# Weight transposes taken apart, the last group's fills in halves, and high parts first in the key and query products

## The chip, the cores and the metric

The kernel runs on one core of one Trainium2 chip. The metric is the device time of one launch in microseconds (us).

## What is computed

For 32 sequences of 64 tokens with 512 channels the kernel computes a cross-attention layer and a feed-forward layer, each with a layer norm ahead of it and a residual sum behind it, all in float32:

```python
x = x + _L0_xattn_ref(_layernorm(x), ctx_4096, ctx_4096, Wq, bq, Wk, bk, Wv, bv, interference, amp, Wo, bo)
x = x + _L0_ffn_ref(_layernorm(x), W, b, A, B, gate_w, gate_b)

# _L0_xattn_ref, 16 heads, dk = 8, M = 4 channels for each
def proj(x, W, bias):
    y = (x @ W.T + bias).reshape(b, s, H, dk, M)
    return jnp.transpose(y, (0, 2, 1, 3, 4))
def interfere(x):
    return x + 0.1 * amp[0] * jnp.einsum('bhsdi,hij->bhsdj', x, interference)
scores = jnp.einsum('bhqdm,bhkdm->bhqkm', qh, kh) / math.sqrt(dk)
weights = jax.nn.softmax(scores, axis=3)
out = jnp.einsum('bhqkm,bhkdm->bhqdm', weights, vh)
return out @ Wo.T + bo

# _L0_ffn_ref: a dense product, and the low-rank adapter of the rank (8, 16, 32, 64) that the gate selects
out = jnp.einsum('bsd,od->bso', hidden_states, W) + b
scores = x @ gate_w.T + gate_b          # top 1 of 4 ranks
return out + final.reshape(bsz, seq, -1)
```

## The kernel before

The 32 sequences go in eight groups of four (NG = 8, 256 tokens, two tiles of 128). Attention of a group is done in eight units: unit u is one half of the heads of sequence u // 2. Each of the five engines runs its own hand-written program; semaphores alone order them. On each engine the instructions run in the order in which they are written.

A float32 product is made of three products of rounded parts: high by high, high by low, low by high (`three`). Each operand is therefore kept as a high part, copied from a PSUM bank by ScalarE (`hi_part`), and a low part, the difference that VectorE makes (`lo_part`). When VectorE has made the low part, the bank is free (`bank_drained`).

Everything that is not attention itself is a "fill" of one of two PSUM banks, used by turns in the order of the names: `c0 c1` and `x0 x1` are the transposes of the next group's context and normed input, `k0` to `k3` and `q0 q1` its key and query products (for a block of 128 channels `k` takes four blocks of three products, 12 in all), `v0 v1` the own value products, `o0 o1` the attention's output products of the group before, `h0 h1` the transposes of its normed sum, `f0` to `f3` its feed-forward products, `xt0 xt1` the transposes of its adapter inputs. `Wo0` to `Wf3` are transposes of weights, done once in the first group. A fill waits until its bank is drained of the fill two names ahead.

The slots say where the fills stand. In every unit TensorE does: the fills of slot 0; the products of the exponentials with the values of the unit before (`probs_v`, line 1173), which wait for ScalarE's exponential (line 649); the turn of the maxima (line 1221), which waits for VectorE's reduction (line 966) and for the low part of the turned output (line 759); the fills of slot 1; the scores for the exponentials (lines 1234 and 1235), which wait for VectorE's shift (lines 975 and 979); the scores to maximise of the next unit (line 1189); and the turn of the output (line 1179). ScalarE and VectorE go through the same slots. VectorE, after the shift, normalises the output, does what is due of the layer norms (`norms`), makes the masked keys and queries of the next sequence (`masks`, lines 781 and 787) and only then the fills of slot 1. GpSimd rounds keys and queries for the scores to maximise (lines 442 and 447) and adds the bias to x1 for the final sum (line 501, `y_begun`).

The first group (ZERO) has no group before it and holds the weight transposes; groups 1 to 6 are the usual ones; the last group (FINAL) has nothing to prepare, so it holds only its own values and the work on group 6, and the early first tile of group 7's output (`O0 H0`). After it (AFTER) come the second tile's output, norm and feed-forward and the last sums. There, and in the last group, VectorE makes the root of the norm itself (`ln_rstd`, lines 687 to 704) in steps that each wait for the one before; in the other groups GpSimd does.

## Time and profile before

| | us |
|---|---|
| median of three runs | 573.12 |
| lowest and highest run | 570.22, 576.61 |
| the profiled execution | 569.01 |
| its span from first to last instruction | 567.2 |
| TensorE busy in the span | 513.5 (91%) |
| VectorE, ScalarE, GpSimd busy | 394.0, 195.4, 194.1 |
| mean granted TensorE clock | 0.973 |

In the profile PE is TensorE, DVE VectorE, ACT ScalarE, POOL GpSimd. A row of a timeline gives the start, the duration and the engine, the source line, what is written from what, and behind it in brackets the idle time of the engine before it with what ended that. Products of TensorE overlap in its pipeline, so a row's duration is more than its share of the time.

### The profile page before, as it was taken

How to read it: one execution, taken by the hardware profiler on the slowest of the kernel's cores; microseconds unless marked ns; L12 is line 12 of the kernel's file. 1: busy time of each engine (PE TensorE's matmuls, PEld its weight loads, DVE VectorE, ACT ScalarE, POOL GpSimd, SP SyncE). 2: the span in 40 equal slices, each digit the busy share in tenths (PEclk: the TensorE clock that was granted, in tenths of full speed). 3: DMA queues.
4: the chain of work that ended last, by engine and by line, in shares of the span. 5: the costliest groups of instructions: out<-in, count | busy, mean ns of one | idle time of the engine just before them, and what ended most of it. 6: DMA issues, size and time to landing. Idle time of an engine off the chain costs nothing.

```text
span 567.2 us, 13877 instructions
## 1 busy us (share of the span) xinstructions
PE 513.5 (91%) x5918; PEld 452.1 (80%) x5918; DVE 394.0 (69%) x957; ACT 195.4 (34%) x380; POOL 194.1 (34%) x296
## 2 busy tenths in 40 slices
PE   3888799799999999999999999999999999868965
PEld 3887688688987898888888898789888888757855
DVE  4677657668776676766866867667676787676645
ACT  1632533234423442244314442344224431241210
POOL 0324620538142543156034804263315612050010
PEclk9988999899999999999999999999999999987997
DMA  6811001002001200110010300120010001000001
GB/s 209 302 39 37 2 22 55 2 2 76 1 1 39 76 1 3 38 40 38 1 39 1 76 2 2 38 75 3 2 38 1 2 1 40 1 1 1 2 37 39
DMA packets 12629, 19.65 MB, mean 35 GB/s; under 512 B 3540, under 2 KB 3540, under 8 KB 12568
## 3 DMA queue, kind: packets, MB, share of 16 engines
q1 hardware_dynamic: 9928, 13.52, 7.3%
q10 hardware_dynamic: 2640, 5.24, 2.6%
q8 instruction: 47, 0.77, 0.6%
q14 instruction: 14, 0.11, 0.1%
HBM read 14.57 MB, written 4.19 MB: 33 GB/s over the span
## 4 chain that ended last, share of the span: by engine, by line
PE 74%; DVE 11%; ACT 7%; DMA 4%; issue 2%; POOL 0%; SPq 0%; DVEq 0%; ACTq 0%; POOLq 0%
PE fill L1069 40%; PE s_exp L1235 11%; PE o_ps L1173 9%; ACT prob L649 4%; PE s_exp L1234 3%; PE turn L1221 2%; DVE actT_lo L759 2%; PE turn L1179 2%; DMA c_in<-in_ctx_dram 2%; DMA v_blk<-in_L_xattn_Wv_dram 2%; PE s_max L1189 2%; DVE cT_lo L759 2%; PE fill L1144 1%; DVE shift L979 1%; PE s_exp L1069 1%
## 5 line engine op out<-in xcount | busy, mean ns | idle before, releaser
L649 ACT ACTIVATE prob<-s_exp 128x1024 f32<-128x1024 f32 x64 | 65.6, 1025 | 157.4 <-PE s_exp L1235 157.2
L442 POOL TENSOR_TENSOR k_top<-qk,chan_mask 128x1024 fp32r<-128x1024 f32 x32 | 67.9, 2122 | 133.1 <-ACT qk L547 122.0
L966 DVE TENSOR_REDUCE top<-s_max 128x16 f32<-128x1024 f32 x64 | 78.1, 1220 | 43.5 <-PE s_max L1189 43.5
L1235 PE MATMUL s_exp<-qk_masked 64*128 64x128 f32 x1024 | 93.4, 301 | 0.0
L1235 PEld LDWEIGHTS s_exp<-qk_masked 64*128 64x128 f32 x1024 | 80.3, 191 | 1.0
L1173 PEld LDWEIGHTS o_ps<-v_blk,prob 128*64 128x64 f32 x2048 | 65.8, 139 | 17.7 <-issue 8.9
L1173 PE MATMUL o_ps<-v_blk,prob 128*64 128x18 f32 x2048 | 72.1, 213 | 4.7 <-ACT prob L649 4.6
L1234 PE MATMUL s_exp<-shift,pick 64*128 64x128 bf16 x512 | 58.9, 220 | 6.1 <-DVE shift L979 6.0
L547 ACT ACTIVATE qk<-fill,bqk 128x256 f32<-128x256 f32 x64 | 28.6, 472 | 84.4 <-PE fill L1069 84.4
L975 DVE TENSOR_SCALAR shift<-turn 128x128 bf16<-128x128 f32 x64 | 18.5, 288 | 48.8 <-PE turn L1221 48.8
L501 POOL TENSOR_TENSOR x_y<-x_y,bf_row 128x512 f32<-128x512 f32 x16 | 20.0, 1277 | 91.6 <-DVE x_y L853 69.0
L560 ACT ACTIVATE v_blk<-fill 64x256 f32<-64x256 f32 x64 | 24.7, 387 | 73.5 <-PE fill L1069 72.9
L461 POOL TENSOR_TENSOR half_vr<-rstd 128x2 f32<-128x2 f32 x39 | 13.9, 356 | 86.1 <-DVE rstd L718 84.1
L1234 PEld LDWEIGHTS s_exp<-shift,pick 64*128 64x128 bf16 x512 | 27.2, 96 | 20.2 <-DVE shift L979 8.2
L1069 PE MATMUL fill<-cT_hi,wT_k_hi 128*128 128x256 f32 x128 | 38.7, 303 | 4.4 <-DVE cT_lo L759 3.7
L781 DVE TENSOR_TENSOR qk_masked<-qk,chan_mask 128x1024 f32<-128x1024 f32 x32 | 41.8, 1306 | 0.0
L1069 PE MATMUL fill<-actT_hi,wT_q_hi 128*128 128x256 f32 x128 | 37.2, 290 | 3.4 <-DVE actT_lo L759 3.4
L979 DVE SCALAR_TENSOR_TENSOR shift<-turn,shift 8x128 bf16<-8x128 f32 x128 | 36.5, 285 | 3.1
L447 POOL TENSOR_TENSOR q_top<-qk,par_mask 128x512 fp32r<-128x512 f32 x32 | 36.9, 1152 | 3.0 <-ACT qk L547 3.0
L1069 PE MATMUL fill<-cT_hi,wT_k_lo 128*128 128x256 f32 x128 | 36.6, 286 | 0.0
L1069 PE MATMUL fill<-cT_lo,wT_k_hi 128*128 128x256 f32 x128 | 36.6, 286 | 0.0
L1069 PE MATMUL fill<-actT_hi,wT_q_lo 128*128 128x256 f32 x128 | 36.0, 282 | 0.0
(192 smaller groups left out, 1245.1 us busy)
## 6 DMA issues: line engine op xcount, KB each, us to landing
x_in<-in_x_dram SPq DMA_DIRECT2D x8, 512.0 KB, 3.7
c_in<-in_ctx_dram SPq DMA_DIRECT2D x8, 512.0 KB, 3.5
out_dram<-x_y SPq DMA_DIRECT2D x7, 512.0 KB, 2.7
qk<-in_L_xattn_Wk_dram ACTq DMA_DIRECT2D x1, 1024.0 KB, 5.0
qk_masked<-in_L_xattn_Wq_dram ACTq DMA_DIRECT2D x1, 1024.0 KB, 6.3
v_blk<-in_L_xattn_Wv_dram ACTq DMA_DIRECT2D x1, 1024.0 KB, 9.7
xbo_pair<-in_L_xattn_Wo_dram ACTq DMA_DIRECT2D x1, 1024.0 KB, 12.0
x_y<-in_L_ffn_W_dram ACTq DMA_DIRECT2D x1, 1024.0 KB, 14.5
```

Of the source, the lines that this page charges most:

```text
L442: nc.gpsimd.tensor_tensor(k_top[b % 2][:], k_sb[par][:, :, toks].unsqueeze(2).broadcast_to([P, KC, M, S]), chan_mask[:].unsqueeze(1).unsqu ...
L447: nc.gpsimd.tensor_tensor(q_top[b % 2][:], q_sb[par][:, :, toks].unsqueeze(2).broadcast_to([P, KC, 2, S]), par_mask[:].unsqueeze(1).unsque ...
L547: last = nc.scalar.activation(dst[:, kb, :], bank[:, kbl * GT:(kbl + 1) * GT], ACT.Identity, bias=bqk[:, w, kb:kb + 1])
L560: last = nc.scalar.activation(dst[:, :, m2 * DK:(m2 + 1) * DK], bank[rows, cols].rearrange("p (n c) -> p n c", c=DK), ACT.Copy)
L649: nc.scalar.activation(prob[:].rearrange("p a b c n -> p (a b c n)"), s_exp[:].rearrange("p a b c n -> p (a b c n)"), ACT.Exp, scale=SCALE)\
L781: nc.vector.tensor_tensor(k_chan[b % 2], k_sb[par][:, :, toks].unsqueeze(2).broadcast_to([P, KC, M, S]), chan_mask[:].unsqueeze(1).unsquee ...
L966: nc.vector.tensor_reduce(top[:, :, 0:2 * M], s_max[:].rearrange("p r k m s -> p r (k m) s"), AX.X, ALU.max)\
L979: last = nc.vector.scalar_tensor_tensor(shift[r0 + 32:r0 + 32 + 2 * M, :], turn[r0:r0 + 2 * M, 0:P], -1.0, shift[r0:r0 + 2 * M, :], ALU.mu ...
L1069: last = mm(dst, a(i_), b(j_), start=(first and n_ == 0), stop=(stop and n_ == 2))
L1173: last = mm(o_ps[a * S:(a + 1) * S, n * VC:(n + 1) * VC], prob[:, r, kbl, mp, a * S:(a + 1) * S], v_blk[:, b, mp, (half * 2 + kbl) * 2 + r ...
L1234: mm(dst, pick[rows, n:n + NE], shift[rows, :], start=True, stop=False)
L1235: last = mm(dst, k_chan[b % 2][rows, kb, 2 * mp:2 * mp + 2].rearrange("p m s -> p (m s)"), q_par[b % 2][rows, kb].rearrange("p a s -> p (a ...
```

## The change

- The root: the first of two steps of the guess is dropped; one operation multiplies the variance's bits by -0.5 and adds the constant. There are 11 in place of 12 steps.
- First group: `Wf0 Wf1` go to slot 0 of unit 3, `Wf2` alone to slot 1 of unit 6, `Wf3` alone to slot 0 of unit 7; `k1`, `k2`, `k3` move up; the first two blocks of group 1's `o0` are done in slot 1 of unit 7, the other two at its usual place.
- Usual groups: the last of the four blocks of `k3` moves from slot 0 to slot 1 of unit 6, ahead of `xt0 xt1`.
- The first block of `k0` and of `q0` does all eight products with the high part of the activations first, after a wait for ScalarE's high part alone, and the four with the low part after the wait for both banks.
- Last group: `v0`, `o0`, `o1` and `v1` are split over two slots; `h0 h1` move to slot 1 of unit 4, `f0 f1` to unit 5, `xt0 xt1` to unit 6, `f2` (in halves) and `H0` to unit 7, `f3` behind the last unit; after it `o1` is begun before the turn that its second half waits for. GpSimd adds the bias for group 6 after the rounding of sequence 2 and the root, not before both roundings; for the last tiles it writes into the free context buffer (`y_last`), tile by tile. VectorE takes the statistics of the first tile one unit earlier.

```diff
-NEWTON_STEPS = 3 * NEWTON + 3
+NEWTON_STEPS = 3 * NEWTON + 2
...
-    ZERO_SLOTS = ((("Wo0", "Wo1"), ("Wo2", "Wo3"), ("x0", "x1"), (), ("c0", "c1"), ("Wf0",), ("Wf1",), ("k3",)),
-                  (("v0",), ("v1",), ("q0",), ("q1",), ("k0",), ("k1",), ("k2",), ("Wf2", "Wf3")))
-    LAST_SLOTS = (((), (), (), (), ("h0", "h1"), (), ("O0",), ("f3",)),
-                  (("v0",), ("o0",), ("o1",), ("v1",), ("f0", "f1"), ("xt0", "xt1"), ("f2",), ("H0",)))
+    ZERO_SLOTS = ((("Wo0", "Wo1"), ("Wo2", "Wo3"), ("x0", "x1"), ("Wf0", "Wf1"), ("c0", "c1"), ("k1",), ("k3",), ("Wf3",)),
+                  (("v0",), ("v1",), ("q0",), ("q1",), ("k0",), ("k2",), ("Wf2",), ()))
+    LAST_SLOTS = (((), (), (), (), ("v1",), ("f0",), ("O0",), ()),
+                  (("v0",), ("o0",), ("o1",), (), ("h0", "h1"), ("f1",), ("xt0", "xt1"), ("f2", "H0", "f3")))
+    LAST_PARTS = {(0, 0): ("v0", (0, 1)), (1, 0): ("o0", (0, 1)), (2, 0): ("o1", (0, 1)),
+                  (3, 0): ("v1", (0,)), (3, 1): ("v1", (1, 2)), (7, 0): ("f2", (0, 1))}
+    LAST_REST = {"v0": (2, 3), "o0": (2, 3), "o1": (2, 3), "v1": (3,), "f2": (2, 3)}
...
+        y_last = c_sb
...
+            def y_sums(it):
...
-                if it.post:
-
-                    for j in range(TT):
-                        made, name = post_tile(it, "o", j)
-                        pool.wait_ge(bank_drained[made.bank(name)], made.drained(name))
-                    pool.wait_ge(y_stored, g * 16)
-                    for j in range(TT):
-                        last = nc.gpsimd.tensor_tensor(y[:, j, :], x1[:, j, :], bf_row[:], ALU.add)
-                    last.then_inc(y_begun, 1)
+                if it is AFTER:
+
+                    for j, root in enumerate((rstd_done[1], normed[1])):
+                        pool.wait_ge(root, NG if j == 0 else NG * TT)
+                        nc.gpsimd.tensor_tensor(y_last[:, j, :], x1[:, j, :], bf_row[:], ALU.add).then_inc(y_begun, 1)
+                elif it.post and it.prep:
+                    y_sums(it)
...
                         round_qk(b, it.parity)
+                        if b == 2 and it is FINAL:
+                            pool.wait_ge(rstd_done[1], g)
+                            y_sums(it)
...
-                nc.vector.tensor_scalar(t.bitcast(I32), v.bitcast(I32), 1, None, ALU.logical_shift_right).then_inc(step, 1)
+                nc.vector.tensor_scalar(r.bitcast(I32), v.bitcast(I32), -0.5, RSQRT_GUESS, ALU.mult, ALU.add).then_inc(step, 1)
                 dve.wait_ge(step, count + 2)
-                nc.vector.tensor_scalar(r.bitcast(I32), t.bitcast(I32), -1.0, RSQRT_GUESS, ALU.mult, ALU.add).then_inc(step, 1)
-                dve.wait_ge(step, count + 3)
...
-                    if u == 3:
-                        x1_made(it, "o0", "o1")
-                        layer_norm(1, g - 1, x1)
+                    if u == 2:
+                        x1_made(it, "o0")
+                        nc.vector.bn_stats(st[:, 1, 0, :], x1[:, 0, :]).then_inc(stats_done[1], 1)
+                    elif u == 3:
+                        x1_made(it, "o1")
+                        ln_stats(1, g - 1, x1, BOTH, (1,))
+                        ln_rstd(1, g - 1)
...
-            def do_fill(it, name):
+            def do_fill(it, name, blocks=range(KC)):
                 g, b = it.g, it.bank(name)
 
-                pe.wait_ge(bank_drained[b], it.free(name))
+                if blocks[0] == 0:
+                    pe.wait_ge(bank_drained[b], it.free(name))
...
-                    if name[0] == "q" and j == 0:
-                        needs("x0", "x1")
-                    if name[0] == "k" and j == 0:
-                        needs("c0", "c1")
                     w, t = (wT["q"], actT) if name[0] == "q" else (wT["k"], cT)
-                    for kbl, kb in enumerate((2 * j, 2 * j + 1) if name[0] == "q" else (j,)):
+                    of = ("x0", "x1") if name[0] == "q" else ("c0", "c1")
+                    kbs = (2 * j, 2 * j + 1) if name[0] == "q" else (j,)
+                    if j == 0:
+                        pe.wait_ge(hi_made, it.split(of[1]))
+                        for part in range(2):
+                            for c in range(KC):
+                                mm(bank[:, 0:GT], w[part][:, c, 0:P], t[0][:, c, :], start=(part == 0 and c == 0), stop=False)
+                        needs(*of)
                         for c in range(KC):
+                            last = mm(bank[:, 0:GT], w[0][:, c, 0:P], t[1][:, c, :], start=False, stop=c == KC - 1)
...
-                    pe.wait_ge(oT_done, (g if name[0] == "O" else g - 1) * UG + (j + 1) * UG // 2)
+                    late = 1 if blocks[-1] < KC // 2 else 0
+                    pe.wait_ge(oT_done, (g if name[0] == "O" else g - 1) * UG + (j + 1) * UG // 2 - late)
...
+            def pieces(it, s, u):
+
+                if it is ZERO and (u, s) == (UG - 1, 1):
+                    do_fill(usual(1, 1), "o0", (0, 1))
+                if it is not FINAL:
+                    if it.post and (u, s) == (6, 0):
+                        do_fill(it, "k3", (0, 1, 2))
+                        return
+                    if it.post and (u, s) == (6, 1):
+                        do_fill(it, "k3", (3,))
+                    for name in it.slots[s][u]:
+                        begun = (2, 3) if (it.g, name) == (1, "o0") else range(KC)
+                        do_fill(it, name, begun)
+                    return
+                if (u, s) in LAST_PARTS:
+                    do_fill(it, *LAST_PARTS[u, s])
+                for name in it.slots[s][u]:
+                    if name != "f3":
+                        do_fill(it, name, LAST_REST.get(name, range(KC)))
...
+            do_fill(FINAL, "f3")
+            probs_v(NG * UG, 1, BG - 1)
+            do_fill(AFTER, "o1", (0,))
+            turn_o(NG * UG)
+            do_fill(AFTER, "o1", (1,))
+            do_fill(AFTER, "o1", (2, 3))
             pe.wait_ge(bank_drained[FINAL.bank("H0")], FINAL.drained("H0"))
+            out_first(0, attention_bank(0), True).then_inc(ag_done, 1)
             out_second(0, half_bank(1), True, True)
-            probs_v(NG * UG, 1, BG - 1)
-            pe.wait_ge(oT_done, NG * UG - 1)
-            turn_o(NG * UG)
-            do_fill(AFTER, "o1")
-            out_first(0, attention_bank(0), True).then_inc(ag_done, 1)
             do_fill(AFTER, "h1")
```

## Rows read from the trace of the kernel before

**Rows 1.** Busy time by stretch: length, five engines' busy, granted clock, DMA share, GB/s.

```profile
172.00:234.00 62.00, 60.15 (x723) 52.87 (x723) 44.34 (x106) 22.39 (x44) 24.59 (x40) 1.00 0.09 32
107.80:111.00 3.20, 3.12 (x7) 2.49 (x8) 1.95 (x4) 0.00 (x0) 0.32 (x1) 0.50 0.00 0
507.00:517.00 10.00, 8.91 (x60) 8.57 (x61) 6.43 (x14) 2.71 (x4) 0.00 (x0) 0.50 0.01 2
524.00:527.50 3.50, 3.50 (x29) 3.08 (x27) 1.15 (x2) 1.19 (x2) 0.00 (x0) 0.51 0.00 0
554.80:561.60 6.80, 5.39 (x23) 4.94 (x22) 3.60 (x25) 0.87 (x2) 0.00 (x0) 0.50 0.01 2
```

**Rows 2.** Waits of PE, whole run: us in total, times, longest.

```profile
PE fill L1069 <- DVE cT_lo L759: 3.7, 7, 0.5
```

**Rows 3.** Waits of PE from 74 to 112 us, first group's second half.

```profile
PE fill L1069 <- DVE wT_f_lo L759: 3.2, 1, 3.2
PE o_ps L1173 <- ACT prob L649: 1.1, 3, 0.6
```

**Rows 4.** Waits of PE from 476 to 500 us, the last group's first units.

```profile
PE o_ps L1173 <- ACT prob L649: 2.8, 4, 0.9
```

**Rows 5.** Timeline of DVE in the last group, the norm in unit 3.

```profile
500.83 1.28 DVE L673 BATCH_NORM_STATS2 st<-x_y 128x6 f32<-128x512 f32 x2
...
502.56 1.31 DVE L687 TENSOR_SCALAR var<-mv 128x2 f32<-128x2 f32 x1
503.90 0.96 DVE L689 TENSOR_SCALAR half_vr<-var 128x2 int32<-128x2 int32 x1
...
506.95 1.22 DVE L966 TENSOR_REDUCE top<-s_max 128x16 f32<-128x1024 f32 x1
```

**Rows 6.** Waits of PE from 518 to 531 us, unit 5 of the last group.

```profile
PE s_exp L1234 <- DVE shift L979: 0.8, 1, 0.8
PE o_ps L1173 <- ACT prob L649: 0.7, 1, 0.7
PE turn L1221 <- DVE oT_lo L759: 0.5, 1, 0.5
```

**Rows 7.** Timelines of DVE and of PE, unit 2 of a usual group.

```profile
250.95 1.29 DVE L759 TENSOR_TENSOR cT_lo<-fill,cT_hi 128x512 fp32r<-128x512 f32 x2
...
252.38 0.36 PE L1069 MATMUL fill<-cT_hi,wT_k_hi 128*128 128x256 f32 x1 [0.53 <-DVE cT_lo L759]
```

**Rows 8.** Timelines of DVE and of PE, unit 6 of a usual group.

```profile
282.39 0.28 DVE L759 TENSOR_TENSOR oT_lo<-turn,oT_hi 128x128 fp32r<-128x128 f32 x1
...
282.89 0.33 PE L1221 MATMUL turn<-ident,top 128*128 128x128 f32 x1
...
285.90 0.33 PE L1179 MATMUL turn<-ident,o_sb 128*128 128x128 f32 x1
```

**Rows 9.** Timelines of PE and of DVE: marks in the last group and the tail.

```profile
476.58 0.33 PE L1179 MATMUL turn<-ident,o_sb 128*128 128x128 f32 x1
...
499.02 0.33 PE L1221 MATMUL turn<-ident,top 128*128 128x128 f32 x1
...
511.79 0.48 PE L1221 MATMUL turn<-ident,top 128*128 128x128 f32 x1
...
538.43 0.30 PE L1221 MATMUL turn<-ident,top 128*128 128x128 f32 x1 [0.35 <-DVE oT_lo L759]
...
548.92 0.69 DVE L853 TENSOR_TENSOR x_y<-fill,xbo_pair 128x512 f32<-128x512 f32 x1 [3.21 <-PE fill L1069]
...
554.53 0.87 PE L1144 MATMUL fill<-ident,xn 128*128 128x128 f32 x4 [3.87 <-DVE xn L702]
```

**Rows 10.** Timeline of DVE, the masks in unit 3 of a usual group.

```profile
261.32 1.58 DVE L781 TENSOR_TENSOR qk_masked<-qk,chan_mask 128x1024 f32<-128x1024 f32 x1
262.82 2.38 DVE L787 TENSOR_TENSOR qk_masked<-qk,par_mask 128x512 f32<-128x512 f32 x1
```

**Rows 11.** The page's costliest groups: busy, mean ns of one, idle before.

```profile
L501 POOL TENSOR_TENSOR x_y<-x_y,bf_row 128x512 f32<-128x512 f32 x16 | 20.0, 1277 | 91.6 <-DVE x_y L853 69.0
```

More of the change, by code:

```diff
@@ L484, in _ @@
                 step(0, 0)
+            def y_sums(it):
+                g = it.g
+                for name in ("o0", "o1"):
+                    pool.wait_ge(bank_drained[it.bank(name)], it.drained(name))
+                pool.wait_ge(y_stored, g * 16)
+                for j in range(TT):
+                    last = nc.gpsimd.tensor_tensor(y[:, j, :], x1[:, j, :], bf_row[:], ALU.add)
+                last.then_inc(y_begun, 1)
             def iteration(it):
@@ L634, in iteration @@
                 for u in range(UG):
-                    if u == 4 and it.post:
-                        act.wait_ge(fill_done, it.done("x1") if it.prep else it.first)
+                    if u == 4 and it.post and it.prep:
+                        act.wait_ge(fill_done, it.done("x1"))
                         ln_apply(1, g - 1, x1, hn)
-                    elif u == 7 and it is FINAL:
+                    if u == 7 and it is FINAL:
                         act.wait_ge(fill_done, it.done("h1"))
@@ L645, in iteration @@
                         norm_x(it)
+                    elif u == 4 and it is FINAL:
+                        act.wait_ge(fill_done, it.first)
+                        ln_apply(1, g - 1, x1, hn)
                     for name in it.slots[1][u]:
@@ L1078, in out_first, with out_second @@
                 return last
-            def out_second(tile, dst, first, stop):
+            def out_second(tile, dst, first, stop, blocks=range(KC)):
                 tok = slice(tile * P, (tile + 1) * P)
-                for c in range(KC):
+                for c in blocks:
                     last = three_onto(dst, lambda i_: actT[i_][:, c, tok], lambda j_: wT["f"][j_][:, c, FN:FN + DM // 2], c,
@@ L1153, in do_fill @@
                     needs(f"xt{j - TT}")
-                    out_lora(j - TT, bank, slice(0, DM), True, False)
-                    last = out_second(j - TT, bank[:, DM // 2:DM], False, True)
-                last.then_inc(fill_done, 1)
+                    if blocks[0] == 0:
+                        out_lora(j - TT, bank, slice(0, DM), True, False)
+                    last = out_second(j - TT, bank[:, DM // 2:DM], False, True, blocks)
+                if blocks[-1] == KC - 1:
+                    last.then_inc(fill_done, 1)
             for name in BEFORE.names:
```

32 lines of the change are left out of this document (16 added, 16 removed).

## The prediction

> **What bounds the kernel now.** I read the busy shares by stretch first, then the waits of TensorE, then the timelines around the longest of them. The reader is to see in the stretches that a usual group is TensorE's: of 62.0 us it is busy for 60.2, at the full granted clock, with VectorE at 44 [rows 1]. So of each of the six usual groups only about 2 us can be taken. Four other stretches in the same rows run at half the clock: 3.2 us at the end of the first group, 10.0 and 3.5 us in the last group, 6.8 us in the tail. Each stands behind an idle TensorE. The waits say what it was idle for: the low parts of the turned blocks, 7 times in the run [rows 2], at the end of the first group exponentials and once 3.2 us for the low part of a weight transpose [rows 3], in the last group exponentials again [rows 4]. Moving work into a wait therefore pays twice where the clock fell, and once elsewhere.
>
> **The sum is made in four parts.** Durations are those of the profiled execution: span 567.2 us, time 569.0 us. The runs shown have a median of 573.1, 4.1 above it; the saving is taken off both.
>
> **1. One step fewer in each hand-written root.** The first operation goes, the second reads the variance itself. Eleven such steps fill the 2.09 us between the end of the dropped operation (504.86) and the reduction at 506.95 [rows 5], so one is worth 0.19. In the prologue it stands on the path: 0.2 us. The other three are in part 4.
>
> **2. The first group.** Now the four transposes of the last Wf pair are apart: Wf2 is in unit 6, Wf3 in slot 0 of unit 7, and half of o0 of group 1 stands in unit 7. o0 no longer waits 3.2 us for a low part that VectorE made only after its masks. The clock does not fall behind it: TensorE was busy for 3.1 of 3.2 us at half speed, which is 1.5 us of loss [rows 1]. Three waits for exponentials, 1.1 us, are here too and get fills ahead of them [rows 3]; the first blocks of part 3 give 0.85 (0.65 for k0, 0.2 for q0, which comes late here for another reason). Together 6.65. New: Wf2 alone is shorter than the way from the turned maximum to the shift, which cost 0.8 behind two transposes [rows 6], so about 0.6 behind four; an estimate of 0.5 for two places more, where the four transposes of Wf3 may be too short for the exponential (mean wait 1.1 / 3) and where q1 needs the bank of Wf0. That is 1.1, bounds 0 and 2. **Sum 5.5.**
>
> **3. Six usual groups.** k0 waits until both low parts of c0 and c1 are made: 1.29 us for two on VectorE, and the first product starts 0.14 after [rows 7]. q0 waits in the same way for x0 and x1. After the change eight products need high parts alone, and the high part of c1 is there when its low part begins. But the block's own bank is still that of c0, so it starts when c0 is drained: one low part earlier, 0.65 us. The other four products come after eight that last as long as the second low part. Bounds: 0, if another wait ends there; 0.65. I take 0.65 twice in each of six groups, 7.8. The quarter of k3 that goes to slot 1 of unit 6 is three products that fall into a wait for the shift, such as the 0.8 us of [rows 6]. The turn ahead of that wait comes 0.22 behind the last low part of oT (282.39 + 0.28) [rows 8], so TensorE cannot arrive much earlier than now; and xt1 takes the bank of k3, so it is queued behind ScalarE's draining of it, and the scores behind xt1. Bounds -0.4 (an estimate: half of the wait comes back) and +0.4 (half of it goes), taken 0.1 a group, 0.6. **Sum 8.4.** The longer use of the bank by k3 delays GpSimd's rounding for the next group, which has slack until the next group's first scores.
>
> **4. The last group and the tail**, between the marks of [rows 9]; M3, M4, M7 are the turns of the maxima of units 3, 4 and 7.
> - 476.58 to M3: 22.4 us. Four waits for exponentials, 2.8 us [rows 4], get half a fill ahead of them; in unit 3 only a quarter stands there, and about half of a mean wait, 0.4, comes back. Saves 2.4.
> - M3 to M4: 12.8 us. Here h0 waited for the normalisation, and what came behind it ran at half clock. Now the transposes of h stand behind M4, and M4 waits for VectorE alone. Its reduction started 7.93 after M3. One of two statistics (half of 1.28) moves to unit 2; the dropped operation took 0.96; its neighbour took 1.31 where 0.19 is usual, and GpSimd was adding and rounding at that time, which now waits for the root [rows 5]. 7.93 - 0.64 - 0.96 - 1.12 is 5.2; the reduction (1.22), the low part (0.28) and 0.22 make 6.9. Saves 5.9.
> - M4 to M7: 26.6 us. At full clock the two half stretches give back 2.6 (5.2 us of the first lie behind M4) and 1.75, and two short waits in unit 5 go, 0.7 and 0.5 [rows 6]. But f0 now stands in slot 0 of unit 5, and its high and low parts behind the masks on VectorE. M4 to the masks is 1.8, as from M3 to the statistics. Then the masks: they lasted 3.88 from 261.32 on while GpSimd was rounding; the second has half the elements of the first and still took 2.38, against half of 1.58, so the lock-free pair is 1.6 shorter or more [rows 10]. GpSimd's two sums of 1.28 [rows 11] start with the root, 1.7 before M4, and the rounding of batch 3 follows, so they meet. Then half of 1.29 and 0.14: f0 starts 6.5 after M4. TensorE is there 3.0 after it, as from 282.89 to 285.90 [rows 8]. New wait 3.5. Saves 2.1.
> - M7 to the sum x1 (548.92): 10.5 us. f3 enters the path, the second half of the first tile's output product, as long but for its two adapter products, leaves it for behind o1. Taken even.
> - x1 to the transposes of h1: 5.6 us. One step (0.2) and, as GpSimd's sum now waits, one stretched step of about 0.8 (an estimate after [rows 5]). Saves 1.0.
> - h1 to the end: 12.7 us, of which 6.8 are at half clock, with TensorE busy for 5.4 of them [rows 1]. At the full clock half of that is back, but the last of it hides behind VectorE's routing: between 0 and 1.9. The wait ahead of h1 shrinks but stays; taken 1.0.
>
> That is 12.4. Off it goes what the clock may take at the new wait of 3.5: nothing, or the 10.0 us stretch again, busy for 8.9, so 4.5; the nearer row is the 3.2 us stretch behind a 3.2 us wait, 1.5. I take 2.3. **Sum 10.1.**
>
> The Trainium skill, page "SBUF — State Buffer", section "Who interferes with whom", speaks against where the roundings now stand: a VectorE instruction with two inputs in SBUF and a GpSimd instruction that reads SBUF lock each other out, and the second to issue waits for the whole of the first. The two masks in [rows 10] agree: they are longer while GpSimd works. By this rule VectorE could lose both draws in unit 4, and the sum above would be 1.6 smaller if the first mask then paid what the second paid.
>
> All four: 0.2 + 5.5 + 8.4 + 10.1 = 24.2. 569.0 becomes 544.8 in its own execution, the median 573.1 becomes **548.9**.
>
> **Rivals.**
> - *The last group gives most of it back.* For it: f0's new wait, masks that are both held up by GpSimd as the second is in [rows 10], and a clock that falls as in [rows 1]. Then the clock takes 4.5, the first mask 1.6 more, and the tail stays at half clock: part 4 is 12.4 - 4.5 - 1.6 - 1.0 = 5.3, the time 553.7. Against it: both ends must come together.
> - *The last group is freed wholly.* Masks and rounding miss each other (1.6) and the clock never falls, in the tail neither (0.9). Part 4 is 12.4 + 1.6 + 0.9 = 14.9, the time 544.1. Against it: 3.5 us is longer than the wait that was enough in the first group.
> - *The first blocks start no earlier*, so that the change does not do what it says: the bank's own wait or the high parts end with the second low part. Parts 2 and 3 lose 0.85 and 7.8; the time is 557.5. For it: the order on ScalarE is unchanged. Against: the second low part is plainly behind the first [rows 7].
> - *Slower: the clock falls in the usual groups.* Place: unit 6, where k3's last quarter, ScalarE's draining and xt1 now stand in a row. A stretch at half clock costs 0.45 us for each us (8.9 busy of 10.0) [rows 1]. It eats the whole gain from 9.0 us per group on; at 12 us it costs 5.4 in each of six, 32.4, and the time is 581.3. Against it: these groups are at the full clock with the waits that are there now.
>
> **How the numbers follow.** Forecast 0.55 (545 to 552), last group given back 0.20, freed 0.16, first blocks unchanged 0.07, slower 0.02. The range 542 to 555 holds the forecast and most of the two last-group cases. About 1% is what a measurement of this kernel can tell from no change: 567.4 to 578.8 is "same". All cases but the last, and some unnamed trouble, end below it: faster 0.96, same 0.02, slower 0.02.
>
> **What would show it.** In the profile after: k0 and q0 about 0.1 us behind the turn ahead of them, and a usual group near 59.8 instead of 61.2 us; no wait of o0 and full clock over the start of group 1; in the last group no wait for h0, a wait of 1 to 2 us at the turn of unit 4, then one of 1.9 (masks free) to 3.5 us (masks locked) at f0, and the clock behind it; near 1 us of waiting at M7; and h1 within 2 us of the products ahead of it. The prediction is wrong if the usual groups keep 61 us, or if the last group from 476.58 to the end, 90.6 us now, stays over 85.

## The result, and the profile after

The changed kernel takes 547.13 us (median of four runs, 544.81 to 548.86), the kernel before beside it 572.69 (four runs, 570.22 to 576.61): a ratio of 0.9545, with a 95% interval from 0.9475 to 0.9616. The median fell by 25.6 us. The profiled execution took 545.56 us with a span of 543.7, which is 23.5 below the span of before (567.2). Its mean granted clock was 0.981.

The stretches below are read from the timelines of TensorE and, for x1, of VectorE. Each begins and ends at an instruction that both kernels have: the turn of the output ("out") or of the maxima (M3, M4, M7) in a unit, the sum x1 and the transposes of h1. The saving forecast is that of the prediction's part.

| stretch | before | after | saved | forecast |
|---|---|---|---|---|
| start to out of unit 2, first group | 74.64 | 78.65 | -4.0 | 0.2 |
| to out of unit 0 of group 1 | 43.43 | 37.29 | 6.1 | 5.5 |
| to out of unit 7 of group 6 | 358.51 | 351.23 | 7.3 | 8.4 |
| to M3 of the last group | 22.44 | 21.04 | 1.4 | 2.4 |
| M3 to M4 | 12.77 | 6.73 | 6.0 | 5.9 |
| M4 to M7 | 26.64 | 23.67 | 3.0 | 2.1 |
| M7 to x1 | 10.49 | 9.54 | 0.95 | 0 |
| x1 to the transposes of h1 | 5.61 | 4.63 | 1.0 | 1.0 |
| h1 to the end | 12.67 | 10.92 | 1.75 | 1.0 |
| taken off for the clock at f0 | | | | -2.3 |

The whole last part saved 14.1 where 10.1 was forecast. Together: -4.0 + 6.1 + 7.3 + 14.1 = 23.5.

The waits of TensorE in the whole run after (us in total, times, longest) answer to [rows 2 to 4]:

```profile
PE turn L1271 <- DVE oT_lo L774: 4.6, 9, 1.3
...
PE fill L1177 <- ACT qk L561: 2.7, 6, 0.5
...
PE o_ps L1204 <- ACT prob L666: 0.2, 1, 0.2
```

The waits of k0 for cT_lo and of o0 for wT_f_lo are gone, and of those for exponentials 0.2 us is left. Two are new or grown: xt1 (line 1177) waits in each usual group for ScalarE's draining of k3, and the turn of the maxima waits for VectorE.

The same stretches of the windows view as in [rows 1] (length, busy time of five engines, granted clock, DMA share, GB/s), then the first units of the last group behind M4, and two stretches of the first 75 us:

```profile
172.00:234.00 62.00, 61.33 (x727) 53.84 (x727) 45.16 (x110) 22.46 (x44) 24.56 (x40) 1.00 0.08 27
104.00:110.00 6.00, 5.86 (x74) 4.78 (x74) 5.73 (x12) 1.94 (x5) 2.22 (x2) 1.00 0.01 3
...
494.94:501.15 6.21, 4.89 (x38) 3.75 (x39) 5.76 (x9) 3.17 (x6) 4.92 (x3) 0.73 0.00 0
501.15:520.00 18.85, 16.97 (x215) 14.72 (x217) 14.70 (x54) 3.65 (x7) 1.26 (x1) 1.00 0.01 2
532.70:543.70 11.00, 5.91 (x38) 4.91 (x38) 6.10 (x35) 1.15 (x3) 1.27 (x1) 0.98 0.13 48
28.00:34.00 6.00, 6.00 (x29) 6.00 (x29) 4.47 (x20) 0.78 (x2) 0.00 (x0) 0.50 0.29 89
69.00:75.00 6.00, 6.00 (x52) 5.62 (x52) 3.29 (x8) 1.54 (x3) 0.00 (x0) 0.50 0.00 0
```

TensorE is busy for 61.33 of 62 us of the usual groups, in place of 60.15. The end of the first group and the tail run at the full clock. Half clock is left behind M4 and early in the run, where there is more of it than before: over 15 to 75 us the mean granted clock is 0.86, in the kernel before 0.94.

TensorE in unit 2 of a usual group, which answers to [rows 7]:

```profile
307.05 0.33 PE L1271 MATMUL turn<-ident,top 128*128 128x128 f32 x1
307.22 0.74 PE L1151 MATMUL fill<-cT_hi,wT_k_hi 128*128 128x256 f32 x4
307.80 0.63 PE L1151 MATMUL fill<-cT_hi,wT_k_lo 128*128 128x256 f32 x4
308.27 0.64 PE L1154 MATMUL fill<-cT_lo,wT_k_hi 128*128 128x256 f32 x4
```

The eight products with high parts start 0.17 us behind the turn, and the four with the low part follow without a gap. In unit 6 [rows 8] it now looks like this:

```profile
456.99 0.30 PE L1271 MATMUL turn<-ident,top 128*128 128x128 f32 x1 [0.22 <-DVE oT_lo L774]
457.05 0.36 PE L1088 MATMUL fill<-cT_hi,wT_k_hi 128*128 128x256 f32 x1
...
457.49 0.27 PE L1177 MATMUL fill<-ident,xam_parts 128*128 128x128 f32 x1
458.22 0.33 PE L1177 MATMUL fill<-ident,xam_parts 128*128 128x128 f32 x1 [0.46 <-ACT qk L561]
458.48 0.24 PE L1283 MATMUL s_exp<-shift,pick 64*128 64x128 bf16 x2
...
460.16 0.33 PE L1210 MATMUL turn<-ident,o_sb 128*128 128x128 f32 x1
```

The quarter of k3 stands behind the turn, xt1 behind ScalarE, and the scores behind xt1. From the turn to the turn of the output are 3.17 us, where [rows 8] have 3.01.

The last group: marks of TensorE and VectorE, which answer to [rows 9]; then the two masks of VectorE (lines 796, 802) and the two roundings of GpSimd (445, 450) in unit 4:

```profile
488.21 0.30 PE L1271 MATMUL turn<-ident,top 128*128 128x128 f32 x1 [0.88 <-DVE oT_lo L774]
494.94 0.30 PE L1271 MATMUL turn<-ident,top 128*128 128x128 f32 x1 [1.34 <-DVE oT_lo L774]
501.15 0.39 PE L1088 MATMUL fill<-wT_f_hi,actT_hi 128*128 128x324 f32 x1 [1.32 <-DVE actT_lo L774]
518.61 0.30 PE L1271 MATMUL turn<-ident,top 128*128 128x128 f32 x1 [1.09 <-DVE oT_lo L774]
528.15 0.69 DVE L868 TENSOR_TENSOR x_y<-fill,xbo_pair 128x512 f32<-128x512 f32 x1 [1.76 <-PE fill L1088]
532.78 0.41 PE L1173 MATMUL fill<-ident,xn 128*128 128x128 f32 x2 [1.47 <-DVE xn L717]
```

```profile
496.72 2.24 DVE L796 TENSOR_TENSOR qk_masked<-qk,chan_mask 128x1024 f32<-128x1024 f32 x1
498.89 1.52 DVE L802 TENSOR_TENSOR qk_masked<-qk,par_mask 128x512 f32<-128x512 f32 x1
...
495.99 1.89 POOL L445 TENSOR_TENSOR k_top<-qk,chan_mask 128x1024 fp32r<-128x1024 f32 x1
497.84 2.02 POOL L450 TENSOR_TENSOR q_top<-qk,par_mask 128x512 fp32r<-128x512 f32 x1
```

Masks and roundings overlap here: the two masks take 3.76 us together, and the second rounding 2.02. Where they do not meet (gated, below), they take 1.90 and 1.04.

### The profile page after: what moved, and what is told of

Its sections match the earlier page's. It is cut to its first block, busy times and chain, and to the rows that moved or that the text cites. A ratio compares the mean times of both kernels' runs of the same rounds, so it can differ in the third digit from the quotient of the medians.

```text
span 543.7 us, 13890 instructions
## 1 busy us (share of the span) xinstructions
PE 509.2 (94%) x5918; PEld 447.5 (82%) x5918; DVE 383.3 (70%) x953; ACT 196.1 (36%) x380; POOL 193.7 (36%) x296
## 4 chain that ended last, share of the span: by engine, by line
PE 79%; DVE 12%; DMA 4%; ACT 2%; issue 1%; POOL 0%; SPq 0%; DVEq 0%; ACTq 0%; POOLq 0%
PE fill L1088 35%; PE s_exp L1284 11%; PE o_ps L1204 11%; PE fill L1151 3%; PE s_exp L1283 3%; PE turn L1271 3%; PE turn L1210 2%; DVE top L985 2%; PE s_max L1220 2%; DMA c_in<-in_ctx_dram 2%; DMA v_blk<-in_L_xattn_Wv_dram 2%; PE fill L1154 2%; PE fill L1142 1%; PE fill L1138 1%; PE fill L1173 1%
## 5 line engine op out<-in xcount | busy, mean ns | idle before, releaser
L445 POOL TENSOR_TENSOR k_top<-qk,chan_mask 128x1024 fp32r<-128x1024 f32 x32 | 63.7, 1990 | 137.8 <-ACT qk L561 118.1
L450 POOL TENSOR_TENSOR q_top<-qk,par_mask 128x512 fp32r<-128x512 f32 x32 | 40.6, 1270 | 1.7 <-ACT qk L561 1.7
L796 DVE TENSOR_TENSOR qk_masked<-qk,chan_mask 128x1024 f32<-128x1024 f32 x32 | 40.6, 1269 | 0.0
L1088 PE MATMUL fill<-wT_f_hi,actT_hi 128*128 128x324 f32 (+1 forms) x112 | 34.0, 303 | 1.3 <-DVE actT_lo L774 1.3
L1088 PE MATMUL fill<-wT_f_lo,actT_hi 128*128 128x324 f32 (+1 forms) x112 | 33.1, 296 | 0.0
L1088 PE MATMUL fill<-wT_f_hi,actT_lo 128*128 128x324 f32 (+1 forms) x112 | 33.0, 295 | 0.0
L1220 PE MATMUL s_max<-k_top,q_top 64*128 64x256 f32 x256 | 31.3, 319 | 1.1 <-POOL q_top L450 1.1
L496 POOL TENSOR_TENSOR x_y<-x_y,bf_row 128x512 f32<-128x512 f32 x14 | 17.5, 1276 | 39.9 <-issue 22.6
L1088 PE MATMUL fill<-cT_hi,wT_k_hi 128*128 128x256 f32 x96 | 29.0, 302 | 0.7 <-DVE actT_lo L774 0.7
## 6 DMA issues: line engine op xcount, KB each, us to landing
xbo_pair<-in_L_xattn_Wo_dram ACTq DMA_DIRECT2D x1, 1024.0 KB, 11.9
```

Of the source, the lines that this page charges most:

```text
L445: nc.gpsimd.tensor_tensor(k_top[b % 2][:], k_sb[par][:, :, toks].unsqueeze(2).broadcast_to([P, KC, M, S]), chan_mask[:].unsqueeze(1).unsqu ...
L450: nc.gpsimd.tensor_tensor(q_top[b % 2][:], q_sb[par][:, :, toks].unsqueeze(2).broadcast_to([P, KC, 2, S]), par_mask[:].unsqueeze(1).unsque ...
L796: nc.vector.tensor_tensor(k_chan[b % 2], k_sb[par][:, :, toks].unsqueeze(2).broadcast_to([P, KC, M, S]), chan_mask[:].unsqueeze(1).unsquee ...
L1088: last = mm(dst, a(i_), b(j_), start=(first and n_ == 0), stop=(stop and n_ == 2))
L1220: last = mm(s_max[:, r, kbl].rearrange("p m s -> p (m s)"), q_top[b % 2][rows, kb].rearrange("p a s -> p (a s)"), k_top[b % 2][rows, kb].r ...
```

## The experiments

All are variants of the changed kernel unless said otherwise. Lengths of units are means over the six usual groups; most units differ by 0.03 us at most between these. One table holds the stretches of all profiles; "out of unit 2" and "second half" are the first two stretches of the table above, M4 - M3 is the way from M3 to M4, and so on:

| kernel | out of unit 2 | second half | unit 2, 6, 7 | M4 - M3 | M7 - M4 | end - h1 | span |
|---|---|---|---|---|---|---|---|
| before | 74.64 | 43.43 | 7.73, 5.74, 7.02 | 12.77 | 26.64 | 12.67 | 567.2 |
| before_again | 74.45 | 43.44 | 7.73, 5.74, 7.03 | 12.77 | 26.65 | 12.78 | 567.2 |
| changed | 78.65 | 37.29 | 7.07, 5.82, 7.03 | 6.73 | 23.67 | 10.92 | 543.7 |
| k3_whole | 78.85 | 37.30 | 7.07, 5.74, 7.02 | 6.73 | 23.66 | 11.86 | 544.4 |
| xt1_next | 78.63 | 37.30 | 7.07, 5.64, 7.13 | 6.73 | 25.16 | 12.22 | 546.1 |
| lo_first | 80.72 | 37.97 | 7.73, 5.82, 7.03 | 6.73 | 24.96 | 10.90 | 555.5 |
| zero_old | 80.08 | 42.89 | 7.07, 5.82, 7.03 | 6.73 | 23.67 | 10.94 | 550.8 |
| fills_whole | 78.31 | 37.32 | 7.07, 5.82, 7.03 | 6.75 | 23.69 | 12.97 | 546.9 |
| stat_early | 77.12 | 37.31 | 7.07, 5.83, 7.03 | 6.72 | 23.68 | 11.00 | 541.7 |
| sums_first | 77.77 | 37.29 | 7.07, 5.82, 7.03 | 9.92 | 21.94 | 12.71 | 546.1 |
| sums_late | 80.42 | 37.31 | 7.07, 5.82, 7.03 | 7.93 | 22.12 | 12.24 | 548.2 |
| gated | 76.58 | 37.31 | 7.07, 5.82, 7.02 | 6.72 | 21.96 | 12.26 | 540.8 |
| bias_first | 72.71 | 37.30 | 7.07, 5.82, 7.02 | 6.73 | 24.98 | 10.94 | 539.2 |
| best | 73.82 | 37.31 | 7.07, 5.73, 7.03 | 6.72 | 22.25 | 11.86 | 537.3 |

The spans of single executions differ by several us through the first column and the last; therefore each experiment is read in its own stretch.

**High parts first.** The old order of the first blocks:

```diff
                     if j == 0:
-                        pe.wait_ge(hi_made, it.split(of[1]))
-                        for part in range(2):
-                            for c in range(KC):
-                                mm(bank[:, 0:GT], w[part][:, c, 0:P], t[0][:, c, :], start=(part == 0 and c == 0), stop=False)
                         needs(*of)
-                        for c in range(KC):
-                            last = mm(bank[:, 0:GT], w[0][:, c, 0:P], t[1][:, c, :], start=False, stop=c == KC - 1)
-                    for kbl, kb in enumerate(kbs):
-                        if kb == 0:
-                            continue
+                    for kbl, kb in enumerate(kbs):
```

> The changed kernel with the first blocks of k0 and q0 in the old order, behind both low parts. Theory (the reordered products save the second low part's time): units 2 and 3 of a usual group become 7.73 us again in place of 7.07, six groups 7.9 us longer; the first group's second half, 37.3 us now from the turn of the output in unit 2 to that in unit 0 of group 1, 0.7 to 0.9 longer. Rival (with the other edits the low parts come early enough): 7.1 stays.

Units 2 and 3 are 7.73 us again, the first group's second half 0.68 longer, and the wait of k0 of [rows 2] is back, with that of q0 (120 to 480 us of the run):

```profile
PE fill L1088 <- DVE actT_lo L774: 3.2, 6, 0.5
PE fill L1088 <- DVE cT_lo L774: 3.2, 6, 0.5
```

So this edit alone gives 6 x (0.66 + 0.63) = 7.7 us in the usual groups, and 0.7 in the first.

**The first group's slots.** ZERO_SLOTS as before, o0 undivided:

```diff
-    ZERO_SLOTS = ((("Wo0", "Wo1"), ("Wo2", "Wo3"), ("x0", "x1"), ("Wf0", "Wf1"), ("c0", "c1"), ("k1",), ("k3",), ("Wf3",)),
-                  (("v0",), ("v1",), ("q0",), ("q1",), ("k0",), ("k2",), ("Wf2",), ()))
+    ZERO_SLOTS = ((("Wo0", "Wo1"), ("Wo2", "Wo3"), ("x0", "x1"), (), ("c0", "c1"), ("Wf0",), ("Wf1",), ("k3",)),
+                  (("v0",), ("v1",), ("q0",), ("q1",), ("k0",), ("k1",), ("k2",), ("Wf2", "Wf3")))
-                if it is ZERO and (u, s) == (UG - 1, 1):
-                    do_fill(usual(1, 1), "o0", (0, 1))
```

> The changed kernel with the first group's slots as in the kernel before and o0 of group 1 undivided. Theory: the wait of o0 for the low part of the last weight transposes (3.2 us) and the fall of the clock behind it come back; the first group's second half takes 37.3 + 4.8 to 5.6 us, about 42.5 (43.4 in the kernel before, less 0.85 for the first blocks). Rival (the first blocks alone did it): under 39.

The second half takes 42.89 us, 5.6 more, with the waits of [rows 3] from 80 to 125 us:

```profile
PE fill L1088 <- DVE wT_f_lo L774: 3.2, 1, 3.2
PE o_ps L1204 <- ACT prob L666: 1.1, 3, 0.6
```

The fall of the clock is back too: behind the wait of 3.2 us, which ends at 112.66, the granted clock is 0.51 from 113.5 to 117 us.

**The quarter of k3.** First undone, then with its supposed cost taken away:

```diff
-                    if it.post and (u, s) == (6, 0):
-                        do_fill(it, "k3", (0, 1, 2))
-                        return
-                    if it.post and (u, s) == (6, 1):
-                        do_fill(it, "k3", (3,))
```

> The changed kernel with k3 undivided in slot 0 of unit 6 again. Theory (xt1 waits for k3's bank, so the move costs): unit 6 of a usual group goes from 5.82 us back to 5.74, the wait of xt1 (0.46) goes and the wait for the shift (0.8) comes back; six groups, 0.5 us shorter. Rival (as the prediction took it, the quarter saves 0.1 a group): unit 6 becomes 5.9 or longer. All other units as in the changed kernel (0.05 us).

```diff
-    SLOTS = ((("o0",), ("v1",), ("c0", "c1"), ("x0", "x1"), ("q1",), ("h0", "h1"), ("k3",), ("f2",)),
-             (("v0",), ("o1",), ("k0", "k1"), ("q0",), ("k2",), ("f0", "f1"), ("xt0", "xt1"), ("f3",)))
+    SLOTS = ((("o0",), ("v1",), ("c0", "c1"), ("x0", "x1"), ("q1",), ("h0", "h1"), ("k3",), ("xt1", "f2")),
+             (("v0",), ("o1",), ("k0", "k1"), ("q0",), ("k2",), ("f0", "f1"), ("xt0",), ("f3",)))
```

> The changed kernel with xt1 moved to slot 0 of unit 7, ahead of f2; k3 stays divided. Theory (unit 6 is bounded by VectorE's way from the reduction over the turn to the shift, 1.3 us behind the turn, and xt1 alone makes it later): from turn to turn of the output 3.01 us in place of 3.16, unit 6 is 5.67; unit 7 grows by xt1's 0.1 to 7.13; a group is 0.05 shorter. Rival (TensorE's work bounds unit 6): unit 6 becomes shorter only by xt1's own 0.1, and the group stays.

Undivided, unit 6 is 5.74 us: the move costs 0.08 a group, 0.5 in all. With xt1 in unit 7 it is 5.64 and unit 7 is 7.13, as expected of the theory; together they are as long as undivided. Waits from 120 to 470 us, first k3_whole, then xt1_next:

```profile
PE s_exp L1278 <- DVE shift L998: 4.6, 6, 0.8
```

```profile
PE s_exp L1283 <- DVE shift L998: 3.2, 6, 0.5
PE turn L1271 <- DVE oT_lo L774: 1.3, 6, 0.2
```

The changed kernel waits 2.7 + 1.3 us in these places and k3_whole 4.6, yet k3_whole is the shorter. Even with xt1 out of the way the quarter brings nothing: the turn waits for VectorE, 0.2 us, so that work taken from ahead of it does not let it come sooner, and from the turn on VectorE's shift sets the scores.

**The last group's halves.** v0, o0, o1 whole, three blocks of v1 in one slot:

```diff
-    LAST_PARTS = {(0, 0): ("v0", (0, 1)), (1, 0): ("o0", (0, 1)), (2, 0): ("o1", (0, 1)),
-                  (3, 0): ("v1", (0,)), (3, 1): ("v1", (1, 2)), (7, 0): ("f2", (0, 1))}
-    LAST_REST = {"v0": (2, 3), "o0": (2, 3), "o1": (2, 3), "v1": (3,), "f2": (2, 3)}
+    LAST_PARTS = {(3, 1): ("v1", (0, 1, 2)), (7, 0): ("f2", (0, 1))}
+    LAST_REST = {"v1": (3,), "f2": (2, 3)}
```

> The changed kernel with v0, o0 and o1 of the last group undivided in slot 1 and three of v1's blocks in slot 1 of unit 3, so that nothing stands ahead of the exponentials' products. Theory (the halves take up the waits for exponentials): units 1 and 2 of the last group become 0.6 to 0.7 us longer each (6.02 and 6.04 now) with waits for the exponential of 0.6 to 0.9; in unit 3 the turn waits less than 0.88 for the low part in exchange for a wait for the exponential, and comes no later against the turn of the output in unit 2. Rival (VectorE sets the units' length there): units 1 and 2 stay within 0.1.

Units 0, 1 and 2 are 6.73, 6.97 and 6.74 us where the changed kernel has 6.02, 6.03 and 6.04 (unit 1 is 0.94 longer, more than expected), with three waits for exponentials (472 to 496 us):

```profile
PE o_ps L1203 <- ACT prob L665: 2.1, 3, 0.9
```

But M3 comes 2.00 us behind the turn of the output of unit 2, where the changed kernel takes 2.95: of the 2.35 us that the halves save in units 0 to 2, they give 0.95 back in unit 3. In all they save the 1.4 us of the table.

**The statistic.** VectorE's statistic of the first tile ahead of the shift of unit 2:

```diff
-                    if u == 2:
-                        x1_made(it, "o0")
-                        nc.vector.bn_stats(st[:, 1, 0, :], x1[:, 0, :]).then_inc(stats_done[1], 1)
-                    elif u == 3:
+                    if u == 3:
...
                     for name in it.slots[0][u]:
                         do_fill(it, name)
+                    if it is FINAL and u == 2:
+                        x1_made(it, "o0")
+                        nc.vector.bn_stats(st[:, 1, 0, :], x1[:, 0, :]).then_inc(stats_done[1], 1)
```

> The changed kernel, in the last group's unit 2 the statistic of the first tile (0.68 us on VectorE) ahead of the shift, where VectorE waits 1.54 us, and not between the shift and the masks. Theory (VectorE's row of statistic, masks and sum makes the reduction of unit 3 late): the wait of the turn of unit 3 goes from 0.88 to 0.2, the way from the turn of the output in unit 0 to this turn from 15.02 to 14.35 us, the rest stays. Rival (the exponentials set it): 15.0 stays.

M3 comes 14.44 us behind the turn of the output of unit 0, in place of 15.02, and waits 0.29:

```profile
486.13 0.30 PE L1271 MATMUL turn<-ident,top 128*128 128x128 f32 x1 [0.29 <-DVE oT_lo L774]
```

So 0.6 of the 0.95 us that unit 3 lost came from the statistic standing in VectorE's row with the masks and the sum.

**GpSimd's sums and roundings.** Three places. First the old one, ahead of both roundings and without a wait for the root:

```diff
-                elif it.post and it.prep:
+                elif it.post:
                     y_sums(it)
...
-                        if b == 2 and it is FINAL:
-                            pool.wait_ge(rstd_done[1], g)
-                            y_sums(it)
```

> The changed kernel with GpSimd's two sums of the last group ahead of both roundings and without the wait for the root, as in the kernel before. Theory (the prediction's term of 1.12: GpSimd's work stretches a small step of the root): one or two steps of the root, 0.17 now, take 1.0 to 1.9 us, and the turn of unit 4 comes 1.1 to 2 us later after that of unit 3 (6.7 now). Rival (the step was slow for another cause): 6.7 stays within 0.2.

M4 comes 9.92 us behind M3, 3.2 more. VectorE's steps of the root and GpSimd's roundings in this kernel:

```profile
490.27 0.17 DVE L701 TENSOR_SCALAR var<-mv 128x2 f32<-128x2 f32 x1
490.47 0.92 DVE L703 TENSOR_SCALAR rstd<-var 128x2 int32<-128x2 int32 x1
491.42 1.81 DVE L706 TENSOR_TENSOR half_vr<-rstd 128x2 f32<-128x2 f32 x1
493.26 0.96 DVE L708 SCALAR_TENSOR_TENSOR half_vr<-half_vr,var 128x2 f32<-128x2 f32 x1
...
490.32 1.04 POOL L450 TENSOR_TENSOR q_top<-qk,par_mask 128x512 fp32r<-128x512 f32 x1
491.32 1.89 POOL L445 TENSOR_TENSOR k_top<-qk,chan_mask 128x1024 fp32r<-128x1024 f32 x1
493.17 1.04 POOL L450 TENSOR_TENSOR q_top<-qk,par_mask 128x512 fp32r<-128x512 f32 x1
```

Three steps of two elements a row end at 491.39, 493.23 and 494.22; the three roundings end at 491.36, 493.21 and 494.21. Each step, 0.17 us alone, ended with the GpSimd instruction that it met. The lost 3.2 us is 0.92 + 1.81 + 0.96 - 3 x 0.17.

Then behind the rounding of sequence 3 instead of 2:

```diff
-                        if b == 2 and it is FINAL:
+                        if b == 3 and it is FINAL:
```

> The changed kernel, in the last group GpSimd's two sums behind the rounding of sequence 3 and not ahead of it; the rounding then runs some 8 us before the masks. Theory (masks and rounding lock each other): the two masks of unit 4 take 1.9 us, as in unit 2 of the same group, not 3.76; the first product of f0 comes 4.7 us behind the turn of unit 4, not 6.2, and its wait of 1.3 goes; 1.5 us shorter from the turn of unit 4 on. Rival (the masks are slow for another cause, or the root's steps now meet the rounding): masks 3.7, or the turn of unit 4 comes 1 to 3 us later.

The masks of unit 4 take 1.90 us and M7 comes 1.55 us sooner behind M4, as expected; not expected was that the rounding, now early, meets a mask of unit 2 (VectorE, then GpSimd, then the windows row of unit 3):

```profile
487.26 2.39 DVE L802 TENSOR_TENSOR qk_masked<-qk,par_mask 128x512 f32<-128x512 f32 x1
...
487.21 1.89 POOL L445 TENSOR_TENSOR k_top<-qk,chan_mask 128x1024 fp32r<-128x1024 f32 x1 [9.16 <-PE s_max L1220]
...
491.00:497.00 6.00, 5.28 (x31) 4.11 (x32) 4.67 (x22) 0.00 (x0) 0.00 (x0) 0.50 0.01 3
```

The mask took 2.39 in place of 0.68, M3 came 1.7 us late behind a wait of 2.59, and unit 3 ran at half clock. The collision had only moved. So in the third variant, with the early statistic, the rounding is held until those masks are done:

```diff
+                        if b == 3 and it is FINAL:
+                            pool.wait_ge(masked, g * BG + 3)
                         round_qk(b, it.parity)
-                        if b == 2 and it is FINAL:
+                        if b == 3 and it is FINAL:
```

> The changed kernel with the early statistic, and in the last group GpSimd rounds sequence 3 directly behind VectorE's masks of unit 2, ahead of the root and of the two sums. Theory (masks and rounding lock each other, and this place meets neither masks nor root): the masks of unit 2 take 1.21 + 0.68 and those of unit 4 1.22 + 0.68 us, no step of the root over 0.3; turn of the output in unit 0 to the turn of unit 3 14.4, to that of unit 4 6.7, to that of unit 7 22.1 (23.67 in the changed kernel). Rival (GpSimd's work meets something else, the reduction of unit 3 or the root): one of these three is 1 us or more longer.

All three stretches came as expected: 14.44, 6.72, 21.96. The masks of unit 4 are alone, the rounding of keys lies 8.7 us ahead of M4 and not 1.0 behind it:

```profile
494.30 1.22 DVE L798 TENSOR_TENSOR qk_masked<-qk,chan_mask 128x1024 f32<-128x1024 f32 x1
495.43 0.68 DVE L804 TENSOR_TENSOR qk_masked<-qk,par_mask 128x512 f32<-128x512 f32 x1
...
483.74 1.90 POOL L445 TENSOR_TENSOR k_top<-qk,chan_mask 128x1024 fp32r<-128x1024 f32 x1 [9.45 <-DVE qk_masked L804]
```

**The first 75 us.** The 4.0 us lost there were in no step of the prediction. The kernel before was profiled a second time, unchanged:

> The kernel before, unchanged, for a second profile. In the first profile the clock was full from 20 to 36 us, in five profiles of the changed kernel and its variants it fell at 26 to 28 us, behind a wait of 2.6 to 3.0 us for the context's load, and the second turn of the output of the first group's unit 2 came 3.1 to 5.8 us later than before. Theory (an accident of the execution, as nothing ahead of that wait was changed): this profile shows the fall too, and the first group's unit 2 ends near 78 us. Rival (the change costs 4 us in the prologue): full clock to 36 us and 74.6 us again.

The theory fell: the clock is full from 20 to 35 us again and unit 2 ends at 74.45. Then the bias products were moved into the wait for the context's load:

```diff
                 if name == "k0":
-                    bias_products()
                     pe.wait_ge(pick_made, 4)
...
+                if name == "c0":
+                    bias_products()
```

> The changed kernel with the bias products of the prologue (2.9 us at full clock) ahead of the turns of c0 and c1, that is in TensorE's wait for the context's load (2.5 to 3.1 us), behind which the clock fell in eight profiles. Theory (the wait is the place of the fall): the wait shrinks under 0.5, the clock stays full from 20 to 34 us, k0 starts near 28.2 us in place of 31.3, and the first group's unit 2 ends at 72 to 74 us in place of 77 to 80. Rival (the fall comes at this time whatever TensorE does): the clock falls at 26 to 28 again and the gain is 2 us at most.

The wait ahead of c0 is gone: c0 is turned directly behind the products. k0 starts at 27.90, behind a wait of 1.18 us for VectorE that the products had filled before, and unit 2 ends at 72.71. Windows of before_again, then of bias_first:

```profile
20.00:35.00 15.00, 11.26 (x99) 10.66 (x99) 10.72 (x32) 9.37 (x20) 4.01 (x7) 1.00 0.48 179
```

```profile
20.00:34.00 14.00, 10.47 (x90) 9.73 (x89) 9.95 (x31) 8.58 (x19) 3.64 (x6) 1.00 0.50 180
34.50:37.50 3.00, 2.65 (x12) 2.25 (x12) 2.62 (x10) 0.60 (x1) 0.00 (x0) 0.51 0.00 0
```

So the early fall goes with that wait: with it (2.1 to 3.1 us; in gated, with 2.1, the profile has a low part of VectorE end it), all ten profiles of the changed kernel and its variants have half clock from 26 to 29 us on, without it none of two (bias_first, best; bias_first has half clock later, from 34.0 to 37.5). But the wait does not always bring the fall. Why the two profiles of the kernel before, with waits of 2.51 and 2.31 us, have no fall, while stat_early with 2.49 and fills_whole with 2.30 have one, stays open: nothing that runs ahead of this wait was changed. The kernel before took 568.7 to 577.7 us in the eleven runs beside best, at mean granted clocks from 0.973 down to 0.961; both profiled ones took 569.0 at 0.973. So its longer executions had more half clock somewhere; whether it was here, no trace shows.

The early fall is also not the whole loss. Up to the end of unit 2 the changed kernel has half clock from 28 to 35, 52 to 55 and 69 to 76 us, some 17 us in all, and the kernel before from 36 to 39 and 50 to 53, some 7. At the 0.45 us for each us of [rows 1], the 10 us more cost some 4.5, an estimate that covers the 4.0. No experiment took the falls at 52 and 69 by themselves, and best still has one from 67.5 to 71.

**All together.** k3 undivided, the early statistic, the gated rounding and the bias products:

> The changed kernel with four further edits together: k3 undivided, the early statistic, the rounding of sequence 3 behind the masks of unit 2 with the sums last, and the bias products in the wait for the context. If the savings add up (each is in a different stretch): first group to the end of its unit 2 72.7 us, its second half 37.3, usual groups 356.8, last group from the turn of the output in unit 0 to the end 68.9 (14.4 + 6.7 + 22.0 + 14.2 + 11 to 12.3); span 535.7, time 537.5 (534 to 541), 6% under the kernel before. Rival (the clock falls at other waits in their place): 541 to 546.

539.88 us (median of six, 539.14 to 542.59): 0.9426 of the kernel before, interval 0.9372 to 0.9481. It is under each run of the changed kernel; the savings nearly add up (span 537.3 against 535.7), with half clock left near 69 us, at M4 and in the tail.

## Why the prediction came out as it did

The time of 548.9 and the sum of 24.2 were close (547.1 and 23.5), but two errors of 4 us cancel in that: the first 75 us lost 4.0, and the last group and the tail gave 4.0 more than forecast. That the total came so near is in part luck.

- **Part 1, the root's step (0.2).** The traces show the step: in the prologue the root takes 2.17 us from its first operation to the one behind its last, in the kernel before 2.37. Whether those 0.2 us shorten the run cannot be seen under the clock's 4.0, and the step was not tried by itself. What failed is that nothing in the first 75 us but this step was thought to differ between the two profiles.
- **Part 2, the first group (5.5).** Right: 6.1. Each undone by itself, the slots are worth 5.6 (zero_old; forecast 4.7, 5.8 less the 1.1 for what is new) and the first blocks 0.7 (lo_first; forecast 0.85). So little of the 1.1 came. The clock did not fall.
- **Part 3, first blocks (7.8).** Right: 7.7. The block starts when the bank of c0 is drained, one low part earlier, and the four late products find theirs ready.
- **Part 3, the quarter of k3 (0.6).** Wrong in sign: -0.08 a group, -0.5 in all, within the bounds of -0.4 to 0.4 a group. The two reasons against it that the prediction named, the turn that waits for VectorE and xt1 behind ScalarE, both held and together outweighed the gain.
- **Part 4, to M3 (2.4).** 1.4. Units 0 to 2 gave 2.35, a little over their three waits of 2.1; unit 3 took 0.95 back. The step that failed is that in unit 3 only half a mean wait, 0.4, would come back: the statistic moved to unit 2 (0.68, counted only as a gain for unit 3) made VectorE's reduction late, and M3 waited for it. stat_early gets 0.6 of it; the other 0.35 was not taken apart.
- **M3 to M4 (5.9).** Right: 6.0, with the wait of 1.34 that was forecast as 1 to 2. That GpSimd's work stretches the root's steps is shown by sums_first, where it costs 3.2. One term of the sum was misread, though. GpSimd's roundings in the kernel before:

```profile
501.95 1.89 POOL L442 TENSOR_TENSOR k_top<-qk,chan_mask 128x1024 fp32r<-128x1024 f32 x1
503.80 1.04 POOL L447 TENSOR_TENSOR q_top<-qk,par_mask 128x512 fp32r<-128x512 f32 x1
```

They end at 503.84 and 504.84, and the two long steps of [rows 5] at 503.87 and 504.86. So the dropped operation's 0.96 was, but for some 0.2, the same meeting as its neighbour's 1.12: about 1.9 of the 2.1 belong to GpSimd's move and 0.2 to the drop. That split is read from these rows; no run has the move without the drop. The sum is the same either way.

- **M4 to M7 (2.1, and -2.3 for the clock).** The start of f0 was forecast 6.5 us behind M4 and came 6.2 behind it, by the masks that were taken as locked: 3.76 (3.88 in [rows 10]). gated shows 1.90 for them free, and a way from M4 to M7 that is 1.7 us shorter. What failed is the term for the clock. The clock fell one wait earlier, behind M4: TensorE began the turn of the output ahead of f0 4.6 us after M4 and not 3.0, waited 1.32 for f0 and not 3.5, and the slow work cost nothing, as VectorE was late anyway. In lo_first and bias_first the clock stayed full behind M4, f0 waited 2.75 and 2.74, and the fall came there: M4 to M7 took 24.96 and 24.98. In xt1_next it fell at both places, and M4 to M7 took 25.16. So the term was real in those three, at 1.3 to 1.5 and not 2.3.
- **M7 to x1 (0).** 0.95. The step that failed set f3 even with the half product and left out three waits of TensorE. TensorE is busy for 9.51 of the 9.54 us, in the kernel before for 8.36 of 10.49: 1.15 us more work, but 2.1 less idle. The waits, here from 538.5 to 549 us in the kernel before, are gone behind M7, since f2's second half and H0 stand ahead of the scores and o1's first block ahead of the turn of the output:

```profile
PE fill L1069 <- DVE oT_lo L759: 0.8, 1, 0.8
PE turn L1179 <- DVE o_sb L917: 0.8, 1, 0.8
PE s_exp L1234 <- DVE shift L979: 0.6, 1, 0.6
```

- **x1 to h1 (1.0), h1 to the end (1.0).** The first right; the second 1.75 in this profile, where the clock did not fall in the tail. Where it did (seven of the variants) the stretch takes 11.9 to 13.0, against 12.67 before: the 1.0 lay between.

The Trainium skill, page "SBUF — State Buffer", section "Who interferes with whom", has it that a VectorE instruction with two SBUF inputs and a GpSimd instruction that reads SBUF exclude each other, and that the later one waits for the whole of the earlier. The trace of sums_first agrees: the two steps with two inputs, 1.81 and 0.96 us, end 0.02 and 0.01 us behind the rounding that they met. The step of 0.92 us has one tensor as input and ended 0.03 us behind its rounding all the same; why, these runs do not show.

Of the rivals, "freed wholly" (544.1) came nearest in the size of part 4 (14.1 against 14.9), but not by its mechanism: masks and rounding met. "The last group gives most of it back" needed a part 4 of 5.3. "First blocks start no earlier" and the clock's fall in the usual groups are excluded by units of 7.07 us and a clock of 1.00.

## What to carry to other kernels

A wait that is filled with work from an earlier slot is worth only what the next wait lets through: ask which engine releases the instruction behind it, as the quarter of k3 and the halves of unit 3 show. Move work on VectorE and GpSimd as a pair, and look at each place that a moved GpSimd instruction passes; a step of 0.17 us can cost 1.8. And compare stretches, not spans, before calling a forecast right: here two errors of 4 us hid each other.
